# A spectral layer and LSTM chain: column degrees, a reordered reflector step, work moved between stages, and a staggered second LSTM stream

## What was changed

- Setup: GpSimd makes the unit matrices first, with a semaphore of their own. Node degrees are summed along rows of A + A^T into columns (two values for each partition), where before they were column sums spread over rows of 256; the inverse roots are turned into rows by two transposes on TensorE. ScalarE saves the transposed adjacency.
- The transposes of the LSTM gate weights leave the setup: one is issued in each of 32 reflector steps of panels 1 and 2, with a ScalarE copy after every fourth. The row sums of the adjacency follow in a later step.
- Reflector step: `between(0)` comes earlier, `nb` is formed ahead of `h`, the reciprocal `rh` later. In the first 128 steps z_low (`low_part`) comes ahead of vy (`first_product`); in the last 126, `vp` comes after the next column. The tile of `v_raw` that holds no lead element is copied ahead.
- Setup of counting: constants move into the first step of panel 1, the rows of off-diagonals ahead of the last panel update, the diagonal is taken in two blocks, scaled by 8 as it is taken, and chains of waits are loosened.
- LSTM: the second stream runs one job behind the first. The first stream's last transposes come ahead of the second's last job, and the next pair's first adjacency product comes ahead of the second stream's transposes. The loop over pairs on TensorE is written out.

```diff
+        ORDER = [(0, 0)]
+        for k in range(1, NJ):
+            ORDER += [(k, 0), (k - 1, 1)]
+        ORDER += [(NJ - 1, 1)]
+        LATER = [2 if step else 0 for _, step, _, _, _ in JOBS]
...
+        def turned_block(j):
+            k, c0, i = panel(j)
+            if k == 1 and 6 <= i < 30:
+                return i - 6
+            return 18 + i if k == 2 and 6 <= i < 14 else None
...
+            nc.gpsimd.memset(ident[:], 0.0).then_inc(units_ready, 1)
+            pool.wait_ge(units_ready, 1)
+            nc.gpsimd.affine_select(out=ident[:], in_=ident[:], compare_op=ALU.not_equal, fill=1.0, base=0,
+                                    pattern=[[-1, P]], channel_multiplier=1).then_inc(units_ready, 1)
+            nc.gpsimd.memset(I_tile[:], 0.0).then_inc(units_ready, 1)
+            pool.wait_ge(units_ready, 3)
+            nc.gpsimd.affine_select(out=I_, in_=I_, compare_op=ALU.not_equal, fill=1.0, base=0,
+                                    pattern=[[P, T], [-1, N]], channel_multiplier=1).then_inc(units_ready, 1)
...
+            nc.gpsimd.tensor_copy(AE[:, :, N + 3:N + 2 * PK:2], I_[:, :, 2:PK + 1]).then_inc(leads_ready, 1)
...
+            act.wait_ge(units_ready, 2)
+            nc.scalar.activation(zr[:, 5:6], ident[:, 0:1], ACT.Sqrt).then_inc(degroot_ready, 1)
             act.wait_ge(deg_ready, 1)
-            nc.scalar.activation(rowC[:], rowB[:], ACT.Sqrt).then_inc(degroot_ready, 1)
-
-            for k in range(8):
-                act.wait_ge(wT_ready, k + 1)
-                nc.scalar.activation(WT[k // 4][:, k % 4 * 4:k % 4 * 4 + 4, :].rearrange("p k d -> p (k d)"),
-                                     banks[4 + k % 4][:, :], ACT.Copy).then_inc(wT_saved, 1)
-            act.wait_ge(rsum_ready, 2)
-            nc.scalar.activation(bias[:], banks[3][:, 256:272], ACT.Copy).then_inc(rsum_saved, 1)
-            nc.scalar.activation(rsum_bc[:], banks[3][:, 0:N], ACT.Copy).then_inc(rsum_saved, 1)
+            nc.scalar.activation(root_col[:], deg_col[:, 1], ACT.Sqrt).then_inc(degroot_ready, 1)
+            for t in range(T):
+                act.wait_ge(S_ready, t + 1)
+                nc.scalar.activation(adjT[:, t, :], banks[t][:, 0:N], ACT.Copy).then_inc(adjT_saved, 1)
...
+                lead, t0, tl, n, odd = j + 1, c0 // P, (j + 1) // P, j + 1, j % 2
                 nb, rh = NB[:, j:j + 1], sc[odd][:, 7:8]
+                if t0 == 0:
+                    act.wait_ge(a_ready, n)
+                    nc.scalar.activation(v_raw[odd][:, 1 - tl:2 - tl], AE[:, 1 - tl, here_a(j):here_a(j) + 1],
+                                         ACT.Copy).then_inc(other_ready, 1)
                 act.wait_ge(floor_ready, n)
                 nc.scalar.activation(sc[odd][:, 0:1], sc[odd][:, 1:2], ACT.Sqrt).then_inc(root_ready, 1)
                 if i == 0 and k > 0:
...
-                for t in range(t0, T):
-                    ins = nc.scalar.activation(v_raw[odd][:, t:t + 1], I_[:, t, lead:lead + 1], ACT.Identity,
-                                               bias=AE[:, t, here_a(j):here_a(j) + 1], scale=nb)
-                ins.then_inc(v_ready, 1)
+                nc.scalar.activation(v_raw[odd][:, tl:tl + 1], I_[:, tl, lead:lead + 1], ACT.Identity,
+                                     bias=AE[:, tl, here_a(j):here_a(j) + 1], scale=nb).then_inc(v_ready, 1)
...
+                if turned_block(j) is not None and turned_block(j) % 4 == 3:
+                    done = turned_block(j) // 4
+                    act.wait_ge(wT_ready, done + 1)
+                    nc.scalar.activation(WT[done // 4][:, done % 4 * 4:done % 4 * 4 + 4, :].rearrange("p k d -> p (k d)"),
+                                         banks[6][:, :], ACT.Copy).then_inc(wT_saved, 1)
...
+            input_copies(0, 0)
             for i in range(PAIRS):
...
+                for k, s in ORDER:
+                    wd, step, _, _, shape = JOBS[k]
+                    if (k, s) == (NJ - 1, 1) and i + 1 < PAIRS:
+                        input_copies(i + 1, 0)
+                    if k == 1:
+                        act.wait_ge(hid_ready, jobs_before(i, 0, s) + 1)
...
             pe.wait_ge(loaded_adj, 16)
 
             for t in range(T):
...
 
-            pe.wait_ge(S_ready, 2)
+            pe.wait_ge(inverse_ready, 1)
             for t in range(T):
-                nc.tensor.matmul(banks[2][:, 0:N], ones[:], S[:, t, :], start=(t == 0), stop=(t == T - 1))
-            for t in range(T):
-                ins = nc.tensor.matmul(banks[3][:, 0:N], ones[:], msk[:, t, :], start=(t == 0), stop=(t == T - 1))
-            ins.then_inc(colsum_ready, 1)
-
-
-            pe.wait_ge(gw_loaded, 64)
-            for k in range(8):
-                if k >= 4:
-                    pe.wait_ge(wT_saved, k - 3)
-                for i in range(4):
-                    blk = 4 * (k % 4) + i
-                    ins = nc.tensor.transpose(banks[4 + k % 4][:, i * P:(i + 1) * P],
-                                              wstage[k // 4][:, blk * P:(blk + 1) * P], ident[:])
-                ins.then_inc(wT_ready, 1)
-
-            pe.wait_ge(deg_ready, 1)
+                ins = nc.tensor.transpose(banks[2][:, t * P:(t + 1) * P],
+                                          inv_col[:, 0, t:t + 1].to_broadcast([P, P]), ident[:])
+            ins.then_inc(spread_inverse, 1)
+            pe.wait_ge(units_ready, UNITS)
...
+            def diagonal_to_rows(t):
+                pe.wait_ge(diag_ready, t + 1)
+                nc.tensor.matmul(banks[0][:, t * P:(t + 1) * P], ones[:], msk[:, t, 0:P], start=True,
+                                 stop=True).then_inc(drow_ready, 1)
...
+                if turned_block(j) is not None:
+                    blk = turned_block(j)
...
+                    ins = nc.tensor.transpose(banks[6][:, blk % 4 * P:(blk % 4 + 1) * P],
+                                              wstage[blk // 16][:, blk % 16 * P:(blk % 16 + 1) * P], ident[:])
+                    if blk % 4 == 3:
+                        ins.then_inc(wT_ready, 1)
...
+            def inputs_times_adj(i, s):
+                pe.wait_ge(x1s_ready, (i * 2 + s + 1) * T)
+                times_adj(x1c[s], s, ax_ready)
+            def turn_hidden(i, s):
+                pe.wait_ge(hid_ready, jobs_before(i, NJ - 1, s) + 1)
+                for t in range(T):
+                    for b in range(C):
+                        ins = nc.tensor.transpose(banks[4 * s + t][:, b * P:(b + 1) * P],
+                                                  hc[s][:, b, t * P:(t + 1) * P], ident[:])
+                    ins.then_inc(hT_ready, 1)
...
+            inputs_times_adj(0, 0)
+            for i in range(PAIRS):
+                inputs_times_adj(i, 1)
...
+                for k, s in ORDER:
+                    wd, step, seq, _, shape = JOBS[k]
+                    if (k, s) == (NJ - 1, 1):
+                        turn_hidden(i, 0)
+                    if k == 0:
+                        pe.wait_ge(h2_saved, (i * 2 + s + 1) * T)
+                    else:
+                        pe.wait_ge(act_done, acts_before(i, k - 1, s) + GATES[k - 1])
...
+                if i + 1 < PAIRS:
+                    inputs_times_adj(i + 1, 0)
+                turn_hidden(i, 1)
...
+            V.tensor_scalar(nudge[:], I_, NUDGE, None, ALU.mult).then_inc(spare_lead, 1)
+            link.post(V.memset(H_row[:, STEPS:N], 1.0))
             dve.wait_ge(loaded_adj, 16)
             for t in range(T):
+                link.post(V.tensor_tensor_reduce(out=wk[:, t, :], in0=adj_sb[:, t, :], in1=I_[:, t, :], scale=1.0, scalar=0.0,
+                                                 op0=ALU.mult, op1=ALU.add, accum_out=diag_col[:, t:t + 1]))
+            for t in range(T):
                 dve.wait_ge(adjT_ready, t + 1)
-                V.tensor_copy(adjT[:, t, :], banks[t][:, 0:N]).then_inc(adjT_saved, 1)
-            dve.wait_ge(adjT_saved, T)
-            link(V.tensor_tensor(S[:], adj_sb[:], adjT[:], ALU.add))
-            V.tensor_scalar(S[:], S[:], 0.5, None, ALU.mult).then_inc(S_ready, 1)
-            dve.wait_ge(S_ready, 1)
-            V.tensor_tensor(msk[:], S[:], I_, ALU.mult).then_inc(S_ready, 1)
-
-            dve.wait_ge(colsum_ready, 1)
-            link(V.tensor_copy(rowD[:], banks[3][:, 0:N]))
-            link(V.scalar_tensor_tensor(out=rowA[:], in0=banks[2][:, 0:N], scalar=2.0, in1=rowD[:],
-                                        op0=ALU.mult, op1=ALU.subtract))
-            V.tensor_scalar(rowB[:], rowA[:], TINY, None, ALU.max).then_inc(deg_ready, 1)
...
-
-            dve.wait_ge(degroot_ready, 1)
-            link(V.reciprocal(rowD[:], rowC[:]))
-            link(V.tensor_tensor(rowD[:], rowD[:], rowB[:], ALU.mult))
...
+                V.tensor_tensor(S[:, t, :], adj_sb[:, t, :], banks[t][:, 0:N], ALU.add).then_inc(S_ready, 1)
+            dve.wait_ge(S_ready, T)
+            link(V.tensor_reduce(deg_col[:, 0], S[:], AX_X, ALU.add))
```

(183 more changed lines are left out.)

255 lines of the change are left out of this document (86 added, 169 removed).

## The computation

```python
def gnn0(features, A, W1, b1, W2, b2):
    deg = jnp.sum(A, axis=0) + jnp.sum(A, axis=1) - jnp.diagonal(A)
    d_inv_sqrt = jnp.where(deg > 0, jax.lax.rsqrt(deg), 0.0)
    L = jnp.diag(deg) - A
    L_norm = d_inv_sqrt[:, None] * L * d_inv_sqrt[None, :]
    _, U = jnp.linalg.eigh(L_norm)
    agg = jnp.einsum('mn,bnd->bmd', U.T, features)
    out = jax.nn.relu(agg @ W1 + b1) @ W2 + b2
    return jnp.einsum('nm,bmd->bnd', U, out)

def gnn1(x, adj, Wg0, bg0, Wg1, bg1, Wih, Whh, bih, bhh):
    h = jax.nn.relu(jnp.einsum('ts,bsh->bth', adj, x @ Wg0 + bg0))
    h = jax.nn.relu(jnp.einsum('ts,bsh->bth', adj, h @ Wg1 + bg1))
    Bv, Tv, Hd = h.shape
    for p in range(1, 5):
        nw = Tv // p
        wins = h[:, :nw * p, :].reshape(Bv * nw, p, Hd)
        last = lstm_last(Wih[p - 1], Whh[p - 1], bih[p - 1], bhh[p - 1], wins)
        idx = jnp.arange(nw) * p + (p - 1)
        h = h.at[:, idx, :].set(last.reshape(Bv, nw, Hd))
    return h

x = layernorm(x + gnn0(x, adj, ...))
x = layernorm(x + gnn1(x, adj, ...))
```

## The kernel as it stood

| what | before |
|---|---|
| median of 3 executions (range) | 1940.67 us (1937.69 to 1940.95) |
| the profiled execution's own time | 1936.61 us |
| its span in the profile | 1934.9 us |
| mean granted TensorE clock | 0.655 |
| PE / PEld busy | 1358.2 us (70%) / 1064.4 us (55%) |
| DVE busy | 1500.8 us (78%) |
| ACT / POOL busy | 751.7 us (39%) / 211.6 us (11%) |
| chain that ended last | DVE 54%, PE 38%, issue 5%, ACT 3% |

### One profiled run, no edit

One profiled execution on the slowest core, in us unless ns is written; L12 is line 12 of the kernel. 1 busy time (PEld: TensorE's weight loads), 2 busy tenths in 40 slices (PEclk: granted clock), 3 DMA queues, 4 the chain that ended last, 5 costly groups with the idle time before them and its releaser, 6 DMA issues.

```text
span 1934.9 us, 25687 instructions
## 1 busy us (share of the span) xinstructions
PE 1358.2 (70%) x5346; PEld 1064.4 (55%) x5346; DVE 1500.8 (78%) x9238; ACT 751.7 (39%) x2159; POOL 211.6 (11%) x871
## 2 busy tenths in 40 slices
PE   4887888888887666666665233312588999999996
PEld 3666666666666656666664022201456567575745
DVE  5887887887887888878788999999956556565646
ACT  2333333333333333333333133332504556566565
POOL 2111111111111111111113000000040000000000
PEclk7555555555555555555555556655989999999998
DMA  5000000000000000000000000000000000000000
GB/s 146 1 1 1 1 1 1 1 1 1 1 1 1 1 1 1 1 1 1 1 1 1 1 1 1 1 0 1 0 0 0 1 1 22 0 22 0 9 13 22
DMA packets 13358, 12.64 MB, mean 7 GB/s; under 512 B 768, under 2 KB 10144, under 8 KB 13216
## 3 DMA queue, kind: packets, MB, share of 16 engines
q1 hardware_dynamic: 13216, 11.23, 2.1%
HBM read 7.03 MB, written 4.19 MB: 6 GB/s over the span
## 4 chain that ended last, share of the span: by engine, by line
DVE 54%; PE 38%; issue 5%; ACT 3%; POOL 0%; DVEq 0%; ACTq 0%; POOLq 0%
PE bank L1102 14%; PE bank L893 8%; DVE rowD L1465 4%; PE bank L852 3%; DVE wk L1307 3%; PE bank L1112 3%; DVE AE L1336 3%; DVE z_low L1331 3%; DVE a_gain L1343 3%; DVE sc L1326 3%; DVE q L1479 2%; DVE xst L1264 2%; DVE H_row L1238 2%; DVE sc L1290 2%; DVE sc L1355 2%
## 5 line engine op out<-in xcount | busy, mean ns | idle before, releaser
L852 PE MATMUL bank<-ident,AE 128*128 128x128 f32 x383 | 148.4, 457 | 211.4 <-DVE AE L1336 202.4
L620 ACT ACTIVATE v_raw<-I_tile,AE,NB 128x1 f32<-128x1 f32 x382 | 133.7, 381 | 243.0 <-DVE NB L1240 243.0
L903 PE MATMUL bank<-AE,yc 128*128 128x2 f32 x764 | 203.8, 360 | 29.5 <-DVE yc L1264 13.4
L903 PEld LDWEIGHTS bank<-AE,yc 128*128 128x128 f32 x764 | 182.0, 319 | 64.1 <-DVE yc L1264 44.0
L893 PEld LDWEIGHTS bank<-AE 128*128 128x128 f32 x764 | 182.5, 319 | 59.8 <-DVE AE L1369 59.8
L613 ACT ACTIVATE sc<-sc 128x1 f32<-128x1 f32 x254 | 51.5, 203 | 404.1 <-DVE sc L1290 404.1
L893 PE MATMUL bank<-AE 128*128 128x2 f32 (+31 forms) x764 | 198.6, 382 | 9.8 <-DVE AE L1369 1.9
L852 PEld LDWEIGHTS bank<-ident,AE 128*128 128x128 f32 x383 | 60.2, 198 | 232.9 <-DVE AE L1336 223.9
L986 PE MATMUL bank<-dx,pair_bf 128*128 128x448 bf16 (+1 forms) x54 | 26.1, 483 | 219.9 <-DVE dx L1431 219.9
L1250 DVE CUSTOM_DVE_ANT_0 xst<-AE,bank 128x256 f32<-128x256 f32 (+7 forms) x382 | 114.7, 325 | 55.9 <-PE bank L852 52.9
L897 PE MATMUL bank<-AE,I_tile 128*128 128x2 f32 (+30 forms) x492 | 149.7, 396 | 0.0
(11 more groups left out here) (491 smaller groups left out, 3249.1 us busy)
## 6 DMA issues: line engine op xcount, KB each, us to landing
out_dram<-xs SPq DMA_DIRECT2D x16, 256.0 KB, 2.4
adj_sb<-in_adj_dram SPq DMA_DIRECT2D x1, 256.0 KB, 2.9
b_bc<-in_L_gnn_b_dram SPq DMA_DIRECT2D x2, 64.0 KB, 4.1
W1s<-in_L_gnn_W_dram SPq DMA_DIRECT2D x1, 64.0 KB, 2.5
W2s<-in_L_gnn_W_dram SPq DMA_DIRECT2D x1, 64.0 KB, 2.5
Wg0s<-in_L_gnn_Wg_dram SPq DMA_DIRECT2D x1, 64.0 KB, 2.2
Wg1s<-in_L_gnn_Wg_dram SPq DMA_DIRECT2D x1, 64.0 KB, 2.2
bg_bc<-in_L_gnn_bg_dram SPq DMA_DIRECT2D x1, 64.0 KB, 4.8
```

The lines of the kernel that those rows point to most:

```text
L620: ins = nc.scalar.activation(v_raw[odd][:, t:t + 1], I_[:, t, lead:lead + 1], ACT.Identity, bias=AE[:, t, here_a(j):here_a(j) + 1], scale=nb)
L852: ins = nc.tensor.transpose(banks[j % 2][:, t * P:(t + 1) * P], AE[:, t, here_a(j):here_a(j) + 1].to_broadcast([P, P]), ident[:])
L903: ins = nc.tensor.matmul(banks[odd][:, N:N + 2], yc[odd][:, 0, t:t + 1].to_broadcast([P, P]), AE[:, t, place:place + 2], start=(t == t0), ...
```

## A guess before measuring

Setup, 254 reflector steps bound by a short VectorE-TensorE loop, and two LSTM streams with TensorE nearly full set the end in turn. Gains 20 + 16 + 7 + 5 = 48 us gave 1893 us, range 1878 to 1910.

## On the chip

Change in run time: -2.2%.

| | before | after |
|---|---|---|
| median of 4 runs, us | 1940.24 (1937.69 to 1940.95) | 1896.97 (1896.58 to 1898.16) |
| ratio, with its 95% interval | 1 | 0.9781 [0.9767, 0.9795] |
| profiled execution: own time, span, us | 1936.61, 1934.9 | 1896.58, 1894.9 |
| mean granted TensorE clock, as the views show it | 0.655 | 0.918 |

The medians differ by 43.3 us and the two profiled executions by 40.0 us, because the one of before happens to be that kernel's quickest.

A forecast was written before the change was run, and what follows sets the result against it.

The forecast's parts named there:

- The prediction's 20 us: Setup: with units first and degrees two columns wide, the first column comes near 11 us instead of 31.55, minus 20 us.
- Early steps: First 128 reflector steps: z_low no longer stands behind the awaited sum; 0.11 us a step, minus 14 us.
- Late steps: Last 126 reflector steps: the column comes earlier, the second vector w does not, both gate TensorE; minus 2 us.
- strongest contrary case: Reflector steps: new order delays w by 0.25 us in all 254, plus 64 us against 32 saved, 1973 us; slower 0.04.
- Counting setup: Diagonal mask to negated points: 12.9 us falls to about 6 with rows prepared during the last panel update; minus 7 us.
- LSTM: LSTM streams: staggering removes most of 9.7 and 5.4 us waits, adds 12 us, tail saves 1.3; minus 5 us.

## Review

### Why the prediction was right or wrong

**The outcome and its main cause.** The prediction was 1893 us, within 1878 to 1910; the kernel took 1897.0, against 1940.2 before. The largest single part of the gain is the setup: TensorE's first reflector step begins at 12.01 us of the span instead of 31.86, 19.85 us earlier. Two things had to leave the way for it, and experiments put each back alone: with the gate weights turned in the setup again the first step began at 25.74 us and the kernel took 1907.7; with the degrees over 128x256 rows again it began at 24.62 and took 1910.5. The prediction's 20 us were right, but it read them from VectorE's chain of operations alone. That the weights had to leave TensorE's way as well is no part of its sum; it said only that turning them fits TensorE's idle time in the steps, which held (the steps took 4.27 and 3.40 us with the weights in them and without). That the units came first was not tried alone.

**Early steps, right.** In the first 128 steps the prediction moved the product z_low, which the next column needs, out from behind the awaited sum vy: 0.11 us a step, 14 us in all. From that sum to the next column the trace shows 0.51 us instead of 0.64, the mean step fell from 4.39 to 4.27 us, and 124 steps gave 14.4. With the order of before in all steps they took 4.39 again. That it is z_low within this order is read from the trace; it was not moved alone.

**Late steps, the term that failed.** In the last 126 steps the prediction said that the column comes earlier "but the second vector w does not", and counted a gain of 2 us. In fact w, the vector whose product TensorE forms next, comes later: its scalar vp moved behind the column, so w comes 1.19 us after the sum vy instead of 1.00 (means over these steps), and from w to VectorE's read of its product it takes as long as it did (0.98 us, 0.97 before). Against that stood 0.12 us from the reciprocal that left the path between w and the next vy (2.21 us instead of 2.33). The mean step rose by 0.07 us, 9.0 us in all. That the place of w sets these steps was shown: with vp and w put ahead of the column in these steps only, the column came later than in either kernel, the step fell to 3.26 us (3.32 before the change, 3.40 after), and the kernel took 1880.0 us, 16.9 less than the change as made. The prediction had named a later w as its strongest contrary case, with 0.25 us in all 254 steps; it came with 0.19, more than half of that made good elsewhere, and in half of the steps. The diff showed vp moving behind the column; that w comes no earlier was priced as if w did not move.

**Counting setup, nearly right.** Forecast 7 us, measured 6.2. The chain from the mask that takes the diagonal to the negated points fell from 12.9 us to 4.3, more than forecast, but 2.05 us came back as a wait for ScalarE: the copy that spreads a row, and that VectorE needs, stands behind a copy that waits for TensorE's product. That is read from the trace; no run moved this copy. The prediction had looked at VectorE's chain only.

**LSTM, right mechanism, term mis-sized.** The prediction took off most of 15.1 us of TensorE's waits, put some 3 us a pair, 12 in all, of new waits in their place, added 1.3 for the tail and was left with 5; by these figures it is 4.4 at most. Measured were 9.5 (7.7 in the pairs, 1.8 in the tail). TensorE's large waits fell from 18.4 us to 9.8: there was more to remove than the 15.1 that were read, as that view began too late, and the new waits came to 9.8 with what was left of the old. With the two streams doing the same job one after the other again, all else kept, the waits were back at 18.3 us and the kernel took 1905.2, 8.3 more.

**The sum.** Gained were 19.85, 14.4, 6.2 and 9.5 us, 0.3 in the graph layers and 1.4 at the panels' boundaries; lost were 9.0 in the late steps and 2.5 in the counting stage: 40.0 us between the two traces, to the rounding, where 48 were forecast. What is missing is the late steps (11, from 2 gained to 9 lost) and the counting stage, which no term of the prediction touched. The LSTM gave 4.5 more than forecast and made good a third of that, which is luck.

### What to carry to other kernels

- When two chains hold the same start back, taking one away shows little of its worth (here either one alone still left the first step near 25 us instead of 12): find the second bound before you price the first, and move both.
- In a loop that goes to another engine and back, find which of its inputs that engine waits for last, and post the operations for that one first, even if another input gets later: 0.14 us a step, 16.9 us here.
- A chain that gets shorter on one engine meets the other engines' order of work: look at what stands, in ScalarE's stream, ahead of the operation that the shorter chain ends on (2.05 us here).
- Before you explain a time by a clock that a view shows, compare how long the same TensorE operations took: here a shown 1.00 and a recorded 0.50 went with the same durations.

### What the runs showed of the hardware

**The 1.00 shown in the steps of the kernel after is no recorded clock.** Windows over the reflector steps of the kernel after and of the one with the weights turned in the setup (stretch; length; busy us and count of PE, PEld, DVE, ACT, POOL; granted clock; DMA share; GB/s):

```profile
26.00:1006.00 980.00, 788.63 (x2952) 642.26 (x2951) 809.16 (x6206) 329.39 (x1259) 165.11 (x765) 1.00 0.01 3
```

```profile
40.00:1019.00 979.00, 777.73 (x2919) 638.14 (x2918) 808.19 (x6204) 325.81 (x1251) 165.08 (x765) 0.50 0.00 1
```

The granted clock is shown as 1.00 (2.4 GHz) and 0.50 (1.2 GHz); in the kernel before it is 0.50. Yet these two kernels have equal steps, 4.27 us and 3.40, and the transposes of the column take 457 ns and the products with two columns 360 ns in the kernels before and after alike. The run with the degrees over rows had one execution at a mean clock of 0.931 and one at 0.649; they took 1910.6 and 1910.3 us. So the mean clock, 0.655 before and 0.918 after, explains no part of the gain.

The traces show where the 1.00 comes from. They keep the clock as entries with a start and a length, and the views show 1.00 where there is none. The first entry of the kernel after starts at 1022.8 us, when its steps are over. The kernel before has entries from 15.9 us on: 1.00 to 26.2 us, then 0.50. The run with the weights in the setup has its first entry at 1.00 from 24.0 to 27.4 us, and the start of its first reflector step lies in it. The two transposes that open this step, in the kernel before, in the kernel after, and in that run:

```profile
31.86 0.66 PE L852 MATMUL bank<-ident,AE 128*128 128x128 f32 x2 [8.93 <-DVE AE L1214]
```

```profile
12.01 0.66 PE L872 MATMUL bank<-ident,AE 128*128 128x128 f32 x2 [1.65 <-DVE AE L1268]
```

```profile
25.74 0.43 PE L884 MATMUL bank<-ident,AE 128*128 128x128 f32 x2 [0.75 <-ACT WhhT L629]
```

They took 0.66 us at a recorded 0.50, 0.66 where nothing is recorded, and 0.43 at a recorded 1.00. The first 16 transposes of weights tell the same. In the run with the weights in the setup they stand ahead of the first entry and took 3.65 us; TensorE had been idle from 10.4 to 18.7 us. In the kernel before, within the entry of 1.00 and after products from 12.58 to 16.2 us, they took 1.97:

```profile
18.03 1.97 PE L833 MATMUL bank<-ident,dx 128*128 128x128 f32 x16 [1.82 <-DMA bstage<-in_L_gnn_bhh_dram]
```

By these durations, and by the equal means above, the steps of the kernel after ran at 1.2 GHz, like those of the kernel before.

The Trainium skill, "TensorE: Matmul & The Clock Gate", section "Terms", estimates the penalty of throttled time as that time times (1 - K/N), where K/N is the granted share of the clock. By it the 0.66 us at half clock would hold an estimated 0.33 us of penalty; this case's trace shows 0.23. What the clock costs the steps as a whole is not shown, since no run has them recorded at 1.00.

The Trainium skill, same page, section "Seeing it yourself", says that such clock events in a trace have been observed to be unreliable on trn2. These traces are in line with that: five of the seven have no entry in their first 1000 us.

**VectorE beside GpSimd's fills.** In the setup of the kernel after, one VectorE operation on 128x2 (L1245) took 1.41 us, while GpSimd filled four tiles one after another from 5.69 to 7.60 us. In the run where both LSTM streams do the same job one after the other, whose setup has the same code, it took 0.46. First the operation and the fill that ended last before it did, in the kernel after, then the same in that run:

```profile
6.24 1.41 DVE L1245 TENSOR_SCALAR deg_col<-deg_col 128x2 f32<-128x2 f32 x1
...
7.08 0.52 POOL L545 MEMSET Z<- 128x512 f32 x1
```

```profile
6.16 0.52 POOL L542 MEMSET bottom<- 128x512 f32 x1
6.25 0.46 DVE L1236 TENSOR_SCALAR deg_col<-deg_col 128x2 f32<-128x2 f32 x1
```

In both it ends within 0.05 us of the end of a fill, and the three other runs with the narrow degrees show 1.25 to 1.41 us, ending with the last fill. The sum and the difference just ahead of it, in the same fills, took 0.69 and 0.16 us with no such wait. So this operation seems to have waited for GpSimd's fills; that is read from the traces, and no run moved them. The change put them there: in the kernel before, with the units made last, they were over at 3.74 us, ahead of VectorE's first operation. It is some 1 us of the setup that the change left to gain.

**A stage without a cause.** The counting rounds, whose code is the same, took 283.7 us before, 286.6 after, 284.7 with the weights in the setup and 287.4 with the degrees in rows; what the stage lost is not explained.
